# A graph attention kernel's first stage: two tiles of x at a time, and one-hots with the digit outside

## The edit

The products with x take two tiles at a time (13 groups; one of the last groups is a single tile), and the turns of a pair go into one bank with one copy. The one-hots are laid out with the digit as the outer axis and the column inside, and the digits to compare with are written out over the columns once. Ten of the 17 rounds of counting now stand among the products with W and seven among those with x, one before each of the first seven pairs; the counts are turned after the tenth group and summed after the eleventh.

```diff
-    COUNTS_AT = 8
+    GROUPED = [(t, t + 1) for t in range(0, NT - U, 2)] + [(NT - U, NT - U + 1), (NT - U + 2,), (NT - U + 3, NT - U + 4)]
+    FLATS = len(GROUPED)
+    COUNTED_WITH_W = 10
+    COUNTS_AT = HROUNDS - COUNTED_WITH_W - 1
...
-        as_numbers = lambda ap, n: ap.bitcast(BF16)[:, 0:n * HA].rearrange("p (a n) -> p a n", n=n)
+        as_numbers = lambda ap, n: ap.bitcast(BF16)[:, 0:n * HA].rearrange("p (n a) -> p n a", n=n)
...
-        digits = ring[0:TN, 4, 64:D].bitcast(BF16)[:, 0:DIGITS]
+        digits = ring[0:TN, 4, 64:D].bitcast(BF16)[:, 0:DIGITS * HA].rearrange("p (n a) -> p n a", n=DIGITS)
...
             for t in range(ROOMS):
-                sp.wait_ge(LS[0]["qk_done"], 2 + WT + t + 1)
+                sp.wait_ge(LS[0]["qk_done"], 2 + WT + t // 2 + 1)
...
+                def first_products(u):
+
+                    tiles = GROUPED[u]
+                    for t in tiles:
+                        if t >= NT - U:
+                            pe.wait_ge(s["row_loaded"][t - (NT - U)], 16)
+                    if tiles[0] < NT - U:
+                        pe.wait_ge(room_loaded[tiles[0] % ROOMS // 2], 32 * (tiles[0] // ROOMS + 1))
+                    pe.wait_ge(s["flat_copied"], u + 1)
+                    chunks = x_group(tiles)
+                    out_ = bank[5 + u % 2][0:2 * R * H, 0:len(tiles) * TN].rearrange("q (i n) -> q i n", n=TN)
+                    for c in range(DC):
+                        last = pe.matmul(out_, wsb[:, c, NQK - 2 * R * H:NQK], chunks[:, :, c, :],
+                                         start=(c == 0), stop=(c == DC - 1))
+                    last.then_inc(s["qk_done"], 1)
...
-                            last = pe.matmul(bank[7][0:DIGITS, 0:DIGITS], hhi[part][:, j, :], hlo[part][:, j, :],
+                            last = pe.matmul(bank[7][0:DIGITS, 0:DIGITS], hhi[part][:, :, j], hlo[part][:, :, j],
...
-                        if done < 3 * (n + 1) // 4:
+                        if done < COUNTED_WITH_W * (n + 1) // WT:
...
+                    for u in range(FLATS):
+                        if done < HROUNDS:
+                            hist(done)
+                            done += 1
+                            if done == HROUNDS:
+                                hist_end()
+                        first_products(u)
+                        if u > 0:
+                            first_turn(u - 1)
+                        if u == COUNTS_AT + 3:
+                            turn_counts()
+                        if u == COUNTS_AT + 4:
+                            sum_counts()
+                    first_turn(FLATS - 1)
...
-            nc.scalar.copy(digits, iota_n[0:TN, 0:DIGITS]).then_inc(numbers_set, 1)
+            nc.scalar.copy(digits, iota_n[0:TN, 0:DIGITS].unsqueeze(2).to_broadcast([TN, DIGITS, HA])).then_inc(numbers_set, 1)
...
-                            last = nc.vector.tensor_tensor(one_hot[:, 0:n, :], digits.unsqueeze(1).to_broadcast([TN, n, DIGITS]),
-                                                           digit[:, bass.ds(off, n)].unsqueeze(2).to_broadcast([TN, n, DIGITS]),
+                            last = nc.vector.tensor_tensor(one_hot[:, :, 0:n], digits[:, :, 0:n],
+                                                           digit[:, bass.ds(off, n)].unsqueeze(1).to_broadcast([TN, DIGITS, n]),
                                                            ALU.is_equal)
```

More of the change, by code:

```diff
@@ L125, in rgat_kernel @@
     E_SPOTS = [[205, 207], [194]]
-    COUNTS_AT = 8
+    GROUPED = [(t, t + 1) for t in range(0, NT - U, 2)] + [(NT - U, NT - U + 1), (NT - U + 2,), (NT - U + 3, NT - U + 4)]
+    FLATS = len(GROUPED)
+    COUNTED_WITH_W = 10
+    COUNTS_AT = HROUNDS - COUNTED_WITH_W - 1
+    assert [t for group in GROUPED for t in group] == list(range(NT)) and COUNTS_AT + 6 < FLATS
     EDGES_AT = 4
@@ L346, in rgat_kernel @@
         HA = HPARTS[0]
-        as_numbers = lambda ap, n: ap.bitcast(BF16)[:, 0:n * HA].rearrange("p (a n) -> p a n", n=n)
+        as_numbers = lambda ap, n: ap.bitcast(BF16)[:, 0:n * HA].rearrange("p (n a) -> p n a", n=n)
         hlo = [as_numbers(ring[0:TN, i, 0:D], DIGITS) for i in range(3)]
         hhi = [as_numbers(ring[0:TN, 3, i * 256:(i + 1) * 256], DIGITS) for i in range(3)]
-        digits = ring[0:TN, 4, 64:D].bitcast(BF16)[:, 0:DIGITS]
+        digits = ring[0:TN, 4, 64:D].bitcast(BF16)[:, 0:DIGITS * HA].rearrange("p (n a) -> p n a", n=DIGITS)
+        assert 2 * (D - 64) >= DIGITS * HA
         assert HA * DIGITS <= 512
@@ L389, in xT_slot, with x_group, first_flat_qk @@
             return flat[:, 0:DC * rows].rearrange("p (c n) -> p c n", c=DC)
+        def x_group(tiles):
+            first = tiles[0]
+            if first < NT - U:
+                room = first % ROOMS
+                at = room * D if (room + 2) * D <= RL * R * HM else AMAX_AT - (ROOMS - room) * D
+                rows = big[:, at:at + 2 * D]
+            else:
+                at = WORK[0] + (first - (NT - U)) * D + (WORK[1] if first - (NT - U) >= 3 else 0)
+                rows = work[:, at:at + len(tiles) * D]
+            return rows.rearrange("p (i x) -> p i x", x=D)[:, :, 0:DC * TN].rearrange("p i (c n) -> p i c n", c=DC)
+        def first_flat_qk(k, n):
+            return ring[0:2 * R * HEADS[0], 6, k % 2 * 2 * P:k % 2 * 2 * P + n * TN]
         def flat_qk(l, k):
@@ L718, in first_turn @@
+                def first_turn(u):
+                    n = len(GROUPED[u])
+                    if u >= 2:
+                        pe.wait_ge(s["qk_copied"], 2 + WT + GROUPED[u - 1][0])
+                    pe.wait_ge(s["flat_copied"], u + 3)
                     pe.sem_inc(turn_gate, 1)
-                    pe.transpose(bank[3 + t % 2][0:TN, 0:2 * R * H], flat_qk(0, t % 2), ident[0:2 * R * H, 0:2 * R * H]
-                                 ).then_inc(s["flat_turned"], 1)
+                    for i in range(n):
+                        last = pe.transpose(bank[3 + u % 2][0:TN, i * 2 * R * H:(i + 1) * 2 * R * H],
+                                            first_flat_qk(u, n)[:, i * TN:(i + 1) * TN], ident[0:2 * R * H, 0:2 * R * H])
+                    last.then_inc(s["flat_turned"], 1)
@@ L722, in flat_products @@
                 def flat_products(t, k):
                     pe.wait_ge(s["xT_ready"], t + 3)
-                    pe.wait_ge(s["flat_copied"], l * NT + t + 2)
+                    pe.wait_ge(s["flat_copied"], l * FLATS + t + 2)
                     pe.wait_ge(s["qk_copied"], t + 1)
@@ L729, in flat_turn @@
                 def flat_turn(t, k):
-                    pe.wait_ge(s["flat_copied"], l * NT + t + 3)
+                    pe.wait_ge(s["flat_copied"], l * FLATS + t + 3)
                     pe.sem_inc(turn_gate, 1)
@@ L1076, in take_flat @@
                 def take_flat(t, k):
-                    act.wait_ge(s["flat_turned"], l * NT + t + 1)
+                    act.wait_ge(s["flat_turned"], l * FLATS + t + 1)
                     gate(s["qk_done"], t + 3)
@@ L1081, in take_nodes @@
                 def take_nodes(t):
-                    gate(s["flat_turned"], l * NT + t + 2)
+                    gate(s["flat_turned"], l * FLATS + t + 2)
                     nc.scalar.copy(qk_node[0:TN, bass.ds(t, 1), 0:2 * R * H].rearrange("p a b -> p (a b)"),
@@ L1090, in store_k, with first_flat, first_nodes @@
                                       qk_node[a:b, bass.ds(U * i, U), R * H:2 * R * H]).then_inc(s["k_stored"], 16)
[L1092 to L1099, removed]
+                def first_flat(u):
+                    n = len(GROUPED[u])
+                    act.wait_ge(s["flat_turned"], u)
+                    gate(s["qk_done"], WT + u + 3)
+                    nc.scalar.copy(first_flat_qk(u, n), bank[5 + u % 2][0:2 * R * H, 0:n * TN]).then_inc(s["flat_copied"], 1)
+                def first_nodes(u):
+                    n = len(GROUPED[u])
+                    gate(s["flat_turned"], u + 2)
+                    nc.scalar.copy(qk_node[0:TN, GROUPED[u][0]:GROUPED[u][0] + n, 0:2 * R * H].rearrange("p i a -> p (i a)"),
+                                   bank[3 + u % 2][0:TN, 0:n * 2 * R * H]).then_inc(s["qk_copied"], n)
                 def x_turns(i, last_turn=False, first=False):
@@ L1125, in _ @@
                                        ).then_inc(s["qk_copied"], DC)
[L1126 to L1130, removed]
+                    stored = 0
+                    for u in range(FLATS):
+                        if u == COUNTS_AT:
                             act.wait_ge(cnt_ready, 1)
                             act.dma_start(node_counts.rearrange("(a b) -> a b", a=DIGITS), digit_counts).then_inc(counts_stored, 16)
-                        if t == COUNTS_AT + 2:
+                        if u == COUNTS_AT + 1:
                             act.wait_ge(counts_stored, 16)
                             act.dma_start(counts, node_counts[0:N].rearrange("(t p) -> t p", p=TN)).then_inc(counts_loaded, 16)
-                        if t > 0 and t % U == 0:
```

(10 more changed lines are left out.)

## The program it belongs to

```python
def rgat_conv(x, W, q, k, b, src, dst, etype, heads, out_ch, n_nodes):
    xr = jnp.einsum('nd,rdf->rnf', x, W)
    oi = xr[etype, dst]
    oj = xr[etype, src]
    qi = oi @ q
    kj = oj @ k
    alpha = jax.nn.leaky_relu(qi + kj, NEG_SLOPE)
    m = jax.ops.segment_max(alpha, dst, num_segments=n_nodes)
    e = jnp.exp(alpha - m[dst])
    z = jax.ops.segment_sum(e, dst, num_segments=n_nodes)
    a = e / (z[dst] + EPS)
    msg = (a[:, :, None] * oj.reshape(-1, heads, out_ch)).reshape(-1, heads * out_ch)
    return jax.ops.segment_sum(msg, dst, num_segments=n_nodes) + b

h = jax.nn.elu(rgat_conv(x, W1, q1, k1, b1, src, dst, edge_type, 4, 192, n))
out = rgat_conv(h, W2, q2, k2, b2, src, dst, edge_type, 1, 768, n)
return _layernorm(x + out)
```

## The kernel as it stood

| | |
|---|---|
| median of 3 runs | 2503.71 us (2503.13 to 2505.06) |
| profiled execution | 2501.75 us, span 2500.1 us |
| TensorE busy | 2428.6 us (97%) |
| VectorE, ScalarE, GpSimd busy | 1350.4, 1057.7, 1605.2 us |
| chain that ended last | TensorE 91%, DMA 3%, GpSimd 2%, VectorE 2% |
| first stage on TensorE, 0 to 100 us | busy 8.24, 14.85, 17.56, 17.42, 15.74 us of each 20 us |
| granted TensorE clock in them | 1.00, 0.67, 0.99, 0.91, 0.88 |
| VectorE in them | busy 13.96, 14.89, 18.71, 17.18, 1.37 us |
| one-hots on VectorE to 220 us | 34 of 504 elements, 68 of 448: 21.6 and 37.8 us |

### One profiled run, no edit

One profiled execution on the slowest core, in us unless ns is written; L12 is line 12 of the kernel. 1 busy time (PEld: TensorE's weight loads), 2 busy tenths in 40 slices (PEclk: granted clock), 3 DMA queues, 4 the chain that ended last, 5 costly groups with the idle time before them and its releaser, 6 DMA issues.

```text
span 2500.1 us, 42702 instructions
## 1 busy us (share of the span) xinstructions
PE 2428.6 (97%) x10313; PEld 1685.6 (67%) x10313; DVE 1350.4 (54%) x2633; ACT 1057.7 (42%) x2985; POOL 1605.2 (64%) x1671
## 2 busy tenths in 40 slices
PE   6899999999989999999989999999998999999998
PEld 2755666666589999999976556666554555555554
DVE  8438566655589888888884324343331332332232
ACT  1111000000189999999975110000002566666664
POOL 1277777767377777777735776666713777777774
PEclk8899999999999999999999999999999999999999
DMA  8642333333289989999843212322225999999996
GB/s 296 192 133 56 95 96 109 96 77 78 63 292 325 320 313 317 317 309 325 298 150 99 87 55 76 89 86 81 68 70 165 342 336 345 335 340 345 337 335 236
DMA packets 164479, 505.16 MB, mean 202 GB/s; under 512 B 55799, under 2 KB 61472, under 8 KB 164131
## 3 DMA queue, kind: packets, MB, share of 16 engines
q0 software_dynamic: 95664, 354.41, 42.2%
q1 hardware_dynamic: 54449, 143.18, 17.8%
q10 hardware_dynamic: 14256, 6.14, 1.1%
HBM read 424.00 MB, written 79.54 MB: 201 GB/s over the span
## 4 chain that ended last, share of the span: by engine, by line
PE 91%; DMA 3%; POOL 2%; DVE 2%; issue 1%; DVEq 0%; ACT 0%; ACTq 0%; SPq 0%; POOLq 0%
PE banks L962 32%; PE banks L1000 23%; PE banks L1024 11%; PE banks L1020 11%; PE banks L847 7%; PE banks L678 3%; PE banks L868 1%; POOL q_fill L1397 1%; PE banks L863 1%; DMA big<-q_fill 1%; POOL big L1410 1%; PE banks L671 1%; PE banks L689 1%; DVE big L1606 1%; DVE ring L1478 1%
## 5 line engine op out<-in xcount | busy, mean ns | idle before, releaser
L1435 POOL DMA_INDIRECT ring<-xr_table,row_idx x704 | 667.8, 949 | 306.8 <-PE banks L1000 95.8
L1410 POOL DMA_INDIRECT big<-k_table,row_idx x700 | 683.8, 977 | 275.5 <-issue 203.3
L1214 ACT ACTIVATE work<-work,wE 128x125 f32<-128x125 f32 x1760 | 552.9, 388 | 37.4 <-DVE work L1874 23.1
L962 PE MATMUL banks<-work 128*125 128x384 f32 x1440 | 497.2, 488 | 0.0
L1000 PE MATMUL banks<-ring,work 128*125 128x193 f32 x2816 | 471.4, 327 | 7.6 <-DMA ring<-xr_table,row_idx 7.6
L1000 PEld LDWEIGHTS banks<-ring,work 128*125 128x125 f32 x2816 | 465.1, 188 | 7.8 <-issue 7.8
L1891 DVE TENSOR_TENSOR big<-big,banks 125x772 f32 x440 | 421.6, 958 | 64.6 <-PE banks L1000 56.3
L1756 DVE TENSOR_TENSOR ring<-ring,banks 125x384 f32<-125x384 f32 x300 | 165.7, 553 | 448.0 <-PE banks L962 446.9
L962 PEld LDWEIGHTS banks<-work 128*125 128x125 f32 x1440 | 263.5, 188 | 167.6 <-issue 0.2
L962 PE MATMUL banks<-big,work 128*125 128x384 f32 x1080 | 373.3, 488 | 0.0
L1236 ACT ACTIVATE work<-rel,wE 128x125 f32<-128x125 f32 x440 | 216.2, 491 | 234.3 <-PE banks L1024 225.2
(11 more groups left out here) (266 smaller groups left out, 1955.0 us busy)
## 6 DMA issues: line engine op xcount, KB each, us to landing
xr_table<-ring SPq DMA_DIRECT2D x75, 337.8 KB
xr_table<-ring SPq DMA_DIRECT2D x75, 336.9 KB
work<-in_L_gnn_W SPq DMA_DIRECT2D x36, 384.0 KB, 6.5
ring<-xr_table,row_idx POOLq DMA_INDIRECT x704, 5.1
big<-k_table,row_idx POOLq DMA_INDIRECT x700, 2.4
work<-in_x_turned SPq DMA_DIRECT2D x25, 375.0 KB, 5.1
out<-work SPq DMA_DIRECT2D x25, 336.0 KB
work<-in_x SPq DMA_DIRECT2D x23, 336.0 KB
```

The source lines that it names most:

```text
L962: last = pe.matmul(bank[b][0:TN, 0:HALF], left_side(left, pair)[:, c, :], right_side(l, left, r)[:, c, :], start=(left in ("A11", "S1", "S ...
L1214: last = nc.scalar.activation(one_hots[l][:, slot, h, :], hot[:, slot, :], ACT.Copy, scale=wE[:, bass.ds(st, 1), h:h + 1].rearrange("p a b ...
L1410: nc.gpsimd.indirect_dma_start(k_at(l, st), None, ktab[l], bass.IndirectOffsetOnAxis(ap=row_idx[:, st:st + 1], axis=0)).then_inc(s["k_gath ...
L1435: nc.gpsimd.indirect_dma_start(row_slot(l, st % GS), None, xrtab[l], bass.IndirectOffsetOnAxis(ap=row_idx[:, st:st + 1], axis=0)).then_inc ...
```

## Measured

The edit cost 1.5% of the run time.

The changed kernel takes 2538.9 us (median of 7 runs, 2536.59 to 2546.7) against 2503.36 us of the runs of before beside it: a ratio of 1.0148, 95% interval 1.0136 to 1.016. It is about 35 us slower, against a forecast of 2506 us with a range of 2496 to 2515 us.

A forecast was written before the change was run, and what follows sets the result against it. The prediction took the chain from the sum of the counts to the scans' end as the bound. With the sum near 101 us as before, nothing was gained, and 2.5 us for a lower clock gave 2506 us, range 2496 to 2515.

The forecast's parts named there:

- What ends the stage: Where TensorE meets the scans: only an earlier sum of the counts gains; the chain from it lasts 84.9 us.
- Pairing tiles gives TensorE little: Products with x: two products of 1.47 us become one of about 2.6 us.
- One-hots cheaper, so products with x start 8 us sooner: First stage: cheaper one-hots on VectorE end the waits of products with W; first products with x some 8 us sooner.
- the likeliest case: The main forecast for the whole kernel: 2506 us; within 0.2% of before had chance 0.42.
- The rival of the forecast, a slower read: Counting rounds: steps of 9 cost twice 0.89 us, histogram ends 8 to 10 us later, about 2514 us; slower overall 0.38.
- Counting done near 84 us, sum near 101 us: End of counting: histogram about 84 us against 81.9; sum of the counts near 101 us, as before.
- the landing of tile 19: Loads before the counts' turn: tile 19 can't land much before 94 us, with transfers 0.88 busy up to 100 us.
- A lower clock after the idle time, 2.5 us: After TensorE idles some 10 us at the meeting point, a lower clock adds 2.5 us.
- The time of 2506 us: Whole kernel: forecast time 2506 us, range 2496 to 2515 us.

## Afterwards

### Why the prediction was wrong

- **What ends the stage: right.** The forecast said that freeing TensorE gains nothing unless the counts are summed sooner, since a chain of 84.9 us leads from their sum to the point where TensorE meets the scans. In the changed kernel this chain took 83.8 us (133.57 to 217.39 us), and TensorE idled 13.66 us in front of its end. With the old layout put back into the change TensorE idled 14.51 us there, and the kernel was still 4.9 us slower than before.
- **"Pairing tiles gives TensorE little": right in size.** A pair took 2.71 us where the granted clock was 1.00, estimated at 2.6 us.
- **One-hots cheaper, so products with x start 8 us sooner: this step failed.** VectorE's one-hots did get cheaper, a round of six from 3.42 us to about 2.45 us. The products with W did stop waiting for them: the idle time before the counting products fell from 9.2 us to 0.4 us. But the likeliest case priced TensorE's reads in steps of 9 at nothing. The rival of the forecast, a slower read, had the right sign, but it priced a round at twice 0.89 us, for a time of 2514 us. A round took 2.88 us, 3.2 times as long as before. Counted from its start to the start of the next work it took 2.80 us, against 0.82 us for an unbroken round before: 1.98 us for each of 17 rounds, or 33.7 us. With the idle time that went away, TensorE spent 21.0 us more on counting than the kernel before, 49.3 us against 28.3 us. The first products with x began at 76.85 us instead of 68.89 us: 8 us later, not sooner. The slow read in steps of 9 is the main cause of the measured outcome: with the layout alone put back, everything else changed, the kernel took 2507.27 us and not 2538.9 us; with the layout alone changed in the old kernel, it took 2523.31 us instead of 2502.34 us.
- **Counting done near 84 us, sum near 101 us: missed.** The count closed at 116.82 us and the sum came at 133.57 us. Even with the old layout they came at 89.63 and 104.91 us. The forecast took the landing of tile 19, not before 94 us, as the bound of the last tiles. It wasn't one: with the old layout the last load of a tile of x was issued at 85.75 us, no such load took over 7.4 us to land, and its pair began only at 98.63 us, as TensorE ran from pair to pair without a wait for a transfer. What set the sum there was TensorE's own order: from 65.66 us on it had six rounds of counting and eleven pairs to do ahead of the sum.
- **A lower clock after the idle time, 2.5 us: right for the place named.** The twelve instructions behind TensorE's idle time at the scans took 6.43 us instead of 4.05 us. What the forecast didn't have is the low clock inside the first stage: five of the pairs took 3.73 to 4.40 us instead of 2.71 us, 7.2 us together (20.79 less 13.55 us).
- The time of 2506 us stands close to that of the change without its steps of 9, 2507.27 us, but in part by luck. That kernel doesn't have the cheaper one-hots that the forecast counted on, and its sum came 3.7 us later than before, set by TensorE's order and not by the transfers. Of the 33 us by which the forecast was off, the layout with its steps of 9 makes up nearly all: 2538.9 us with it and 2507.27 us without.

The two halves don't add up: the layout alone costs 21 us, the rest of the change 4.9 us, both together 35 us. The traces show two parts of the gap. The new order with the old layout kept TensorE on counting for 23.1 us, its idle time before the products included, and not 28.3 us as the old order did, so steps of 9, at 49.3 us in either order, cost 26.2 us there and not 21.0 us. And the products with x took 5.5 us longer with steps of 9 than without in the new order (34.3 against 28.8 us, by the pairs at the low clock), but 1.7 us longer in the old one (34.8 against 33.1 us). These shares were read from the traces and not tested by themselves.

### What to carry to other kernels

An innermost axis that is good for the engine that writes a tile can be bad for the engine that reads it: price both sides, in the reader's own unit. Here the writer's one-hots became 18.9 us cheaper and the reader's products 29.8 us dearer. And before freeing an engine, ask what it will meet next: with the old layout put back, TensorE came 14.51 us early to one point and waited all of it away there.

### What the runs showed of the hardware

- TensorE's products of 56 weights' columns with 56 streamed bf16 columns came every 33 ns at a step of one element (0.82 us for 25, at the full clock), every 72 ns at a step of 5 and every 112 ns at a step of 9. A round of 25 with either operand alone in steps of 9 lasted 2.71 or 2.77 us, against 2.88 us with both.
- The time of a round in steps of 9 didn't follow TensorE's clock. From its start to the start of the next work it took 2.80 us at 24.55 us, where the granted clock was 0.50 (1.2 GHz), and 2.81 us at 49.12 us, where it was 1.00 (2.4 GHz). In the kernel before, with steps of one, a round took 1.30 us at 24.49 us, at 0.50, and 0.83 us at 28.99 us, at 1.00.
- The granted clock fell while the trace shows TensorE busy for 20.00 us of each 20 us: with rounds in steps of 9 between the pairs it was 0.83 from 80 to 120 us, a mean of the two levels 1.2 and 2.4 GHz. With steps of 5 it was 1.00 from 80 to 100 us, and so it was with the old layout and the same order, as this stretch of that kernel shows:

```profile
80.00:100.00 20.00, 20.00 (x161) 10.85 (x159) 8.61 (x16) 3.02 (x12) 0.00 (x0) 1.00 0.76 283
```

- The Trainium skill's page SBUF — State Buffer, section "Door 1: The DMA port swizzle", says that SBUF has lines of 16 bytes, that each access that goes to a new line pays, and that bf16 can therefore step by 8 elements for free. The steps of 5 contradict the last part: 1.88 us a round, not 0.89 us. The first part fits: 56 columns in steps of 5 cover some 35 such lines, in steps of 9 each column has its own, and 72 ns for 35 and 112 ns for 56 are both about 2 ns a line. That is an estimate from the page's lines and two steps; no other step above one was run. At a step of one the 56 columns fill 7 lines, and by 2 ns a line the read would take 14 ns of the 33 ns, so something else set the pace there.
